# R, K and V spikes taken from the guessed membrane, keeps made by ScalarE, one comparison to verify

## The diff under test

VectorE takes the spikes of R, K and V (1.0 or 0) from the guess in place of the keeps, and ScalarE makes the keeps out of them (0.5 - 0.5 * spike), one activation for each of the three. The three scans of half A run in a row, and `z_norm(B)` comes behind the third. One comparison of the scanned membrane with the spikes replaces the pair that made spikes and compared them with the keeps. The spikes are 1.0 and not 0.5, so the factors in the product of K and V and in y go. `rescan` and `keeps` go; the output layer has their work in line, its keep now waited for ahead of `meanwhile`.

```diff
@@ -222,7 +222,7 @@
             raw_done mid_done
             attT_done proj_ps resn_done xT_ps hi_done lo_done router_ps scores_done lead_done tanh_done top_done comb_done
             z_done zT_ps zT_done rkv_ps rkv_filled rkv_copied y_done wo_ps x1n_done x1T_ps x1T_done lif1_ps f_filled
-            spiked kept lif2_ps d_filled g_ps x2b_done wrong_found proved redone_f redone_ps redone_d chain""".split()
+            rkv_spiked rkv_kept spiked kept lif2_ps d_filled g_ps x2b_done wrong_found proved redone_f redone_ps redone_d chain""".split()
         of_half = [namedtuple("HalfSignals", half_signals)(*[sem(f"{n}_{h}") for n in half_signals])
                    for h in range(HALVES)]
         experts_loaded = [sem(f"experts_loaded{g}") for g in range(GROUPS)]
@@ -816,6 +816,13 @@
                            rkv_in[:, k, end - LEAD_B * LONG:end].rearrange("p (s r) -> p r s", r=LONG), ACT.Copy)\
                     .then_inc(of_half[A].rkv_copied, 1)
 
+            def rkv_keep_of(h):
+
+                for c in range(RKV):
+                    act.wait_ge(of_half[h].rkv_spiked, c + 1)
+                    activation(rkv_keep[:, c, h * HN + 1:(h + 1) * HN + 1], rkv_spike[:, c, span(h)], ACT.Copy,
+                               scale=-HALF, bias=HALF).then_inc(of_half[h].rkv_kept, 1)
+
             def ffn_fill(h):
                 to = of_half[h]
                 act.wait_ge(to.x1T_ps, 1)
@@ -854,12 +861,14 @@
                          (2, 0): lambda: rkv_copy(A, 0), (3, 0): lambda: rkv_copy(A, 1), (4, 0): lambda: rkv_copy(A, 2),
                          5: lambda: [rkv_lead(k) for k in range(RKV)]})
             copy_sum(B1, acc)
+            rkv_keep_of(A)
             z_features(B)
             rkv_fill(B)
             read_count(IN_FRONT, A)
             for k in range(RKV):
                 rkv_copy(B, k)
             ffn_fill(A)
+            rkv_keep_of(B)
             read_count(IN_FRONT, B)
             ffn_fill(B)
             ffn_keep(A)
@@ -973,7 +982,7 @@
                 count = count_of(IN_FRONT, h)
                 with pool.If(count > 0):
                     pool.wait_ge(of_half[h].y_done, 1)
-                    run(rkv, h, HALF)
+                    run(rkv, h, 1.0)
                     gated_sum(h)
                 pool.drain().then_inc(of_half[h].proved, 1)
 
@@ -991,8 +1000,6 @@
 
                 start = h * HN
                 g.tensor_tensor(kv_spike[:, span(h)], rkv_spike[:, 1, span(h)], rkv_spike[:, 2, span(h)], ALU.mult)
-                pool.drain()
-                g.tensor_scalar(kv_spike[:, span(h)], kv_spike[:, span(h)], 1.0 / (HALF * HALF), None, ALU.mult)
                 if h == A:
                     g.memset(redo_h[:], 0.0)
                 else:
@@ -1007,8 +1014,6 @@
                     g.tensor_copy(redo_h[:], h_state[:, now])
                     pool.drain()
                 g.tensor_tensor(y_fm[:, span(h)], rkv_spike[:, 0, span(h)], h_state[:, span(h)], ALU.mult)
-                pool.drain()
-                g.tensor_scalar(y_fm[:, span(h)], y_fm[:, span(h)], 1.0 / HALF, None, ALU.mult)
                 pool.drain()
 
             def x2_with_bias(h):
@@ -1288,12 +1293,17 @@
                     pass
 
             def keep_of(layer, u, h, c):
-                to = layer.keep[:, c, h * HN + 1:(h + 1) * HN + 1]
-                if layer is rkv:
-                    seg = SHORT if h == A else LONG
-                    return v.tensor_scalar(to.rearrange("p (s r) -> p s r", r=seg),
-                                           rkv_guess[h][:, c].rearrange("p r s -> p s r"), V_TH, HALF, ALU.is_lt, ALU.mult)
-                return v.tensor_scalar(to, u[:, c, span(h)], V_TH, HALF, ALU.is_lt, ALU.mult)
+                return v.tensor_scalar(layer.keep[:, c, h * HN + 1:(h + 1) * HN + 1], u[:, c, span(h)], V_TH, HALF,
+                                       ALU.is_lt, ALU.mult)
+
+            def rkv_spikes(h):
+
+                seg = SHORT if h == A else LONG
+                for c in range(RKV):
+                    v.tensor_scalar(rkv_spike[:, c, span(h)].rearrange("p (s r) -> p s r", r=seg),
+                                    rkv_guess[h][:, c].rearrange("p r s -> p s r"), V_TH, None, ALU.is_ge)\
+                        .then_inc(of_half[h].rkv_spiked, 1)
+                    meanwhile()
 
             def scan(layer, h, c):
                 start = layer.u[:, c, HN - 1:HN] if h else 0.0
@@ -1301,27 +1311,6 @@
                 return v.tensor_tensor_scan(layer.u[:, c, span(h)], layer.keep[:, c, span(h)],
                                             layer.x[:, c, first:first + HN], start, ALU.mult, ALU.add)
 
-            def keeps(layer, h):
-
-                kept = []
-                for c in range(layer.u.shape[1]):
-                    kept.append(st.did(keep_of(layer, layer.u, h, c)))
-                    meanwhile()
-                return kept
-
-            def rescan(layer, h, kept, between=nothing):
-
-                if h == B:
-
-                    dve.wait_ge(of_half[A].proved, layer.check + 1)
-                for c, step in enumerate(kept):
-                    if c and c == len(kept) - 1:
-                        between()
-                    st.settle(step)
-                    ins = st.did(scan(layer, h, c))
-                    meanwhile()
-                st.settle(ins)
-
             def count_room(layer, h):
 
                 if check_no(layer.check, h):
@@ -1346,21 +1335,31 @@
             def z_norm(h):
                 normalise(ln_z, lambda j: z_tok[:, j], lambda j: moe_out[0][:, j], tiles_of(h), of_half[h].z_done, h)
 
-            def rkv_check(h, kept, between=nothing):
+            def rkv_check(h, between=nothing):
+
                 dve.wait_ge(of_half[h].rkv_copied, 2 * RKV if h == A else RKV)
-                rescan(rkv, h, kept, between)
+                if h == B:
+
+                    dve.wait_ge(of_half[A].proved, IN_FRONT + 1)
+                for c in range(RKV):
+                    dve.wait_ge(of_half[h].rkv_kept, c + 1)
+                    scanned = st.did(scan(rkv, h, c))
+                    meanwhile()
+                between()
                 count_room(rkv, h)
-                check(rkv, h, mismatch[:, 0:RKV])
-                st.did(v.scalar_tensor_tensor(kv_spike[:, span(h)], rkv_spike[:, 1, span(h)], 1.0 / (HALF * HALF),
-                                              rkv_spike[:, 2, span(h)], ALU.mult, ALU.mult))
+                st.settle(scanned)
+                v.scalar_tensor_tensor(mismatch[:, 0:RKV], rkv_u[:, :, span(h)], V_TH, rkv_spike[:, :, span(h)],
+                                       ALU.is_ge, ALU.not_equal).then_inc(of_half[h].wrong_found, 1)
+                meanwhile()
+                st.did(v.tensor_tensor(kv_spike[:, span(h)], rkv_spike[:, 1, span(h)], rkv_spike[:, 2, span(h)], ALU.mult))
                 meanwhile()
                 st.settle()
                 start = h_state[:, HN - 1:HN] if h else 0.0
                 st.did(v.tensor_tensor_scan(h_state[:, span(h)], h_decay[:], kv_spike[:, span(h)], start, ALU.mult, ALU.add))
                 meanwhile()
                 st.settle()
-                v.scalar_tensor_tensor(y_fm[:, span(h)], rkv_spike[:, 0, span(h)], 1.0 / HALF, h_state[:, span(h)],
-                                       ALU.mult, ALU.mult).then_inc(of_half[h].y_done, 1)
+                v.tensor_tensor(y_fm[:, span(h)], rkv_spike[:, 0, span(h)], h_state[:, span(h)], ALU.mult)\
+                    .then_inc(of_half[h].y_done, 1)
 
             def x1_stats(h):
                 dve.wait_ge(of_half[h].wo_ps, 1)
@@ -1404,7 +1403,14 @@
                                                   d_u[:, 0, HN - 1:HN] if h else 0.0, ALU.mult, ALU.add))
                 meanwhile()
                 st.settle(ins)
-                rescan(out, h, keeps(out, h))
+                st.settle(st.did(keep_of(out, d_u, h, 0)))
+                meanwhile()
+                if h == B:
+
+                    dve.wait_ge(of_half[A].proved, BEHIND + 1)
+                ins = st.did(scan(out, h, 0))
+                meanwhile()
+                st.settle(ins)
                 check(out, h, mismatch[:, FCH:FCH + 1])
 
             def g_stats(h):
@@ -1440,11 +1446,10 @@
             weigh(A1, E - 1)
             z_stats(A)
             rkv_a = rkv_segments(A, SHORT)
-            kept_a = []
 
             def rkv_a_end():
                 go_on(rkv_a)
-                kept_a.extend(keeps(rkv, A))
+                rkv_spikes(A)
 
             mixture(B1, {(0, 1): lambda: z_norm(A),
                          1: lambda: go_on(rkv_a, 7),
@@ -1452,7 +1457,7 @@
                          **{e: lambda: go_on(rkv_a, 4) for e in range(2, E - 1)}, E - 1: rkv_a_end})
             weigh(B1, E - 1)
             z_stats(B)
-            rkv_check(A, kept_a, lambda: z_norm(B))
+            rkv_check(A, lambda: z_norm(B))
             rkv_b = rkv_segments(B, LONG)
             go_on(rkv_b, 6)
```

(3 more changed lines are left out.)

## The program it belongs to

```python
def lif_step(v, x_t):
    v = v + (x_t - v) * TAU_INV            # 0.5
    s = spike(v - V_TH)                    # 1.0 where v >= 1.0
    v = v * (1.0 - s)
    return (v, s)

def step(carry, inp):
    h, vr, vk, vv = carry
    r_in, k_in, v_in = inp
    vr, r = lif_step(vr, r_in)
    vk, k = lif_step(vk, k_in)
    vv, v = lif_step(vv, v_in)
    h = h * DECAY + k * v
    y = r * h
    return ((h, vr, vk, vv), y)

x1 = layernorm(residual + yT @ Wo, ln1_g, ln1_b)
s1 = lif_scan(x1 @ W1 + b1)                # 512 wide
ffn_out = lif_scan(s1 @ W2 + b2)
return layernorm(x1 + ffn_out, ln2_g, ln2_b)
```

## The kernel as it stood

| | |
|---|---|
| time, median of 3 runs | 188.77 us (188.49 to 189.06) |
| profiled execution, its own time | 188.58 us |
| its span, slowest core (core 3) | 186.8 us |
| span of the 8 cores | 186.3 to 186.8 us |
| mean granted TensorE clock, cores | 0.943 to 0.963 |
| PE busy | 157.5 us (84%), dummy products among it |
| DVE (VectorE) busy | 145.0 us (78%) |
| ACT (ScalarE) busy | 68.6 us (37%) |
| POOL (GpSimd) busy | 28.0 us (15%) |
| chain that ended last | PE 56%, DVE 32%, issue 4%, ACT 3%, POOL 3% |

### One profiled run, no edit

The page is one execution under the profiler, slowest core; times in us unless marked ns, Lnnn a source line. Parts: engine busy times, 40 slices in busy tenths (PEclk is TensorE's granted clock), DMA queues, the critical chain, the costliest instruction groups (busy, mean ns, idle before and its releaser), DMA issues.

```text
span 186.8 us, 3211 instructions; the slowest of 8 cores (186.3 to 186.8 us)
## 1 busy us (share of the span) xinstructions
PE 157.5 (84%) x1037; PEld 122.7 (66%) x1037; DVE 145.0 (78%) x581; ACT 68.6 (37%) x191; POOL 28.0 (15%) x59
## 2 busy tenths in 40 slices
PE   7999999999899998865047882499789999999994
PEld 2667769999799984433012442135479977899993
DVE  0696598666769898978999989999997896637663
ACT  3259334332566640427000146100235543453330
POOL 4325940710200003030000210002100001200000
PEclk9999999999999999999858999559999999999999
DMA  5799100000000000000000000000000000000000
GB/s 95 222 340 311 64 2 0 0 5 0 4 0 2 0 4 0 0 2 0 2 0 0 0 4 0 2 0 0 0 4 2 2 0 5 0 28 4 0 0 28
DMA packets 2817, 5.27 MB, mean 28 GB/s; under 512 B 368, under 2 KB 1648, under 8 KB 2672
## 3 DMA queue, kind: packets, MB, share of 16 engines
q1 hardware_dynamic: 2800, 5.06, 9.0%
HBM read 4.80 MB, written 0.26 MB: 27 GB/s over the span
## 4 chain that ended last, share of the span: by engine, by line
PE 56%; DVE 32%; issue 4%; ACT 3%; POOL 3%; POOLq 1%; DVEq 0%
PE down_bank L441 12%; DVE seg_v L1272 8%; PE down_bank L332 6%; DVE warm_u L1262 4%; DVE experts_f L1262 3%; PE up_a L320 3%; PE up_b L320 3%; PE up_b L322 3%; PE up_b L321 3%; PE up_a L321 3%; PE up_a L322 3%; PE side L464 3%; DVE hidden L1193 2%; PE side L326 2%; PE side L396 2%
## 5 line engine op out<-in xcount | busy, mean ns | idle before, releaser
L332 PE MATMUL down_bank<-warmer 128*128 128x512 bf16 x128 | 36.0, 428 | 10.5 <-DVE experts_f L1262 9.2
L441 PE MATMUL down_bank<-down_w,hidden 128*128 128x128 f32 x240 | 32.1, 277 | 0.7 <-DVE hidden L1193 0.4
L332 PEld LDWEIGHTS down_bank<-warmer 128*128 128x128 bf16 x128 | 13.1, 107 | 26.7 <-DVE experts_f L1262 9.6
L441 PEld LDWEIGHTS down_bank<-down_w,hidden 128*128 128x128 f32 x240 | 29.4, 191 | 1.3 <-issue 1.1
L722 ACT ACTIVATE silu<-up_a 128x256 f32<-128x256 f32 x32 | 12.3, 385 | 23.8 <-PE up_a L322 18.9
L1272 DVE SCALAR_TENSOR_TENSOR seg_v<-warm_u 128x64 f32<-128x64 f32 (+2 forms) x88 | 19.2, 223 | 1.3
L320 PE MATMUL up_a<-x_hi,experts_lo 128*128 128x256 f32 x56 | 18.9, 337 | 1.0 <-DVE hidden L1193 1.0
L320 PE MATMUL up_b<-x_hi,experts_lo 128*128 128x256 f32 x64 | 18.5, 289 | 0.0
L322 PE MATMUL up_b<-x_lo,experts_hi 128*128 128x256 f32 x64 | 18.0, 281 | 0.0
L321 PE MATMUL up_b<-x_hi,experts_hi 128*128 128x256 f32 x64 | 17.9, 280 | 0.0
L1193 DVE TENSOR_TENSOR hidden<-silu,up_a 128x256 f32<-128x256 f32 x32 | 13.3, 416 | 5.3 <-ACT silu L722 5.2
(11 more groups left out here) (241 smaller groups left out, 295.6 us busy)
## 6 DMA issues: line engine op xcount, KB each, us to landing
experts_f<-in_experts SPq DMA_DIRECT2D x4, 512.0 KB, 9.8
down_w<-in_down SPq DMA_DIRECT2D x1, 1024.0 KB, 11.5
x_tok<-in_x SPq DMA_DIRECT2D x1, 256.0 KB, 3.5
attn_w<-in_attn_w SPq DMA_DIRECT2D x1, 256.0 KB, 4.5
rkvo_w<-in_rkvo SPq DMA_DIRECT2D x1, 256.0 KB, 10.6
lif_w<-in_lif_w SPq DMA_DIRECT2D x1, 256.0 KB, 10.8
lif_f<-in_lif_w SPq DMA_DIRECT2D x1, 256.0 KB, 11.6
out_x<-moe_out SPq DMA_DIRECT2D x2, 128.0 KB, 1.9
```

What stands on the lines that cost most here:

```text
L332: mm(bank[:], warmer[:, 0:P], warmer[:], start=True, stop=True)
L441: last = mm(down_bank[:, at * C:(at + 1) * C], hidden[:, e % 2, c, j * P:(j + 1) * P], down_w[:, e, c], start=(c == 0), stop=(c == CHUNKS ...
```

## Expected

Around both checks, latency chains through VectorE, not its busy sum, set the end. Terms +0.2 - 0.3 + 0.27 + 0.1 made about +0.2 us, part perhaps given back; forecast 188.9 us, range 188.3 to 189.5.

## On the chip

The edit hardly moved the run time (+0.34%).

| | before | after |
|---|---|---|
| time, median of 14 runs each | 188.75 us (188.36 to 189.44) | 189.22 us (189.02 to 190.83) |
| profiled execution, its own time | 188.58 us | 189.13 us |
| its span, slowest core (core 3 in both) | 186.8 us | 187.3 us |
| DVE busy | 145.0 us | 144.7 us |
| ACT busy | 68.6 us | 70.9 us |

The changed kernel takes 1.0034 times the time of the kernel before (95% interval 1.0018 to 1.0049): it is slower, by 0.2 to 0.5%. VectorE has 0.3 us less to do and yet stands on more of the chain.

The account below looks back on a forecast made before the run.

Parts of the forecast that it names:

- waiting for the output layer's keep: Output layer's check: its keep, waited for ahead of the other chain's step, was to cost 0.1 us.
- Half A, the term that missed: From scans to z_norm(B): three scans delay it 0.1 us; if scans slow GpSimd's rstd, the third slows it further; taken +0.2 us.
- Half B, gain and return: R, K, V check: one comparison brings y 0.3 us earlier; the other chain's lost step returns as a pair, +0.27 us.
- the six keeps on ScalarE: ScalarE makes them where it is idle at both checks, so they are hidden and cost nothing.
- the earlier end of VectorE's check of half A: It brings nothing: half B's products and, behind them on ScalarE, half A's proving count run from z_norm(B).
- a step that half B's chain might gain: Interleaved chains: a step gained by half B's chain may give back part of the about +0.2 us; no size given.
- the way to 189.5 us: Strongest way to slower: third scan holds GpSimd back in full, lost step isn't returned, PE's clock falls in a longer wait.
- Within 0.3%: Whole kernel's time: the outcome of no change beyond 0.3%, chance 0.70, against faster 0.14 and slower 0.16.

## Looking back

### Why the time rose by 0.34% where 0.1% was forecast

**The main cause, which the prediction did not have.** The largest part of the loss is a side effect of the length of VectorE's instruction stream. The change made the stream one instruction shorter ahead of the feed-forward check of half B, so that the first scan of that check became instruction number 610. Something costs 0.37 us ahead of number 610. Before the change that number was the wait for ScalarE's f_keep, which lasts anyway; now it is the scan behind the wait, and the scan starts 1.13 us behind the start of f_keep in place of 0.76. Four kernels show that it goes with the number: one more instruction on VectorE, early or late, took the gap away (0.76 us in both), one less in the kernel before brought it in (1.13 us, and 189.33 us against 188.87, ratio 1.0043), and with two more ahead it stood before the gate product that was then number 610 (0.66 us idle in place of 0.29). With a late memset as the only edit the stretch from z of half B to the end fell from 112.31 to 112.07 us. That is less than 0.37, because TensorE's dummy products then end last ahead of the count of half B. These shares come from the stretches of one profiled execution each, as medians of eight cores; the times alone hardly tell the two kernels apart (1.0023, 1.0001 to 1.0046, with the late memset; 1.0034, 1.0018 to 1.0049, without).

What the engine does at number 610 stays open, but the traces show that instructions are loaded there. In each of the eight kernels, on all eight cores, the DMA queue that carries instructions (q14) moves one block of 8192 bytes, and only one, between 147 and 151 us. Where number 610 is the wait for f_keep, the block starts 0.55 to 0.86 us behind the end of f_keep; where it is the scan, 1.13 to 1.44 us behind it, at least 0.62 us behind the start of the scan; where it is the gate product, at least 0.64 us behind the start of that product. So the block moves with number 610. As it starts behind the gap, the gap is not the wait for this block. The Trainium skill, page "Runtime: NRT & Kernel Launch", section "Instruction fetch mechanics", says that a sequencer loads its instructions in blocks by a queue of its own and that the crossing of a block is mostly hidden. A crossing at 610 would fit the block that the traces show, and it was hidden where VectorE waited for ScalarE there anyway (0.76 us). That the crossing is what takes the 0.37 us elsewhere is not shown.

**The second cause: the order of a wait in the output layer.** The prediction put 0.1 us on waiting for the output layer's keep ahead of the interleaved step. It measured 0.13 us in half A (0.47 us from keep to scan in place of 0.34). In half B, where there is no interleaved step, the new order took 0.33 us in place of 0.40. With the old order put back beside the late memsets the stretch fell from 112.07 to 111.93 us and the kernel took 188.79 us against 188.79, ratio 1.0003 (0.9991 to 1.0014). These two causes are 0.38 of the 0.44 us that the stretch grew by (111.87 to 112.31 us), and with both undone no slowdown is left that the times show. TensorE's clock had no part in it: the mean granted clock of the cores was 0.943 to 0.963 before and 0.943 to 0.964 after.

**Half A, the term that missed.** Half A's check has the layer norm of z of half B in it, whose rstd GpSimd works out while VectorE scans. The prediction took +0.2 us: 0.1 us because three scans in a row would end behind the rstd, and the rest because the third scan might slow GpSimd further. Both failed. From the first scan to the layer norm it is 1.78 us, before 1.79: the scans start 0.58 us apart, so VectorE comes free as the rstd ends. And the rstd takes 0.99 us with scans beside the whole of it, as it did with scans beside its first half: the third scan adds nothing. In both kernels a scan is running as the rstd starts; whether that one makes it slower than the 0.73 us elsewhere stays open. Putting the layer norm behind the third scan was worth nothing either way (from the statistics of z of half B to those of x1 of half A 8.84 and 8.83 us).

**Half B, gain and return.** The prediction said that the single comparison brings the output y of the recurrence 0.3 us earlier, and that the step of the other chain that it no longer hides comes back as a pair at 0.27 us. The statistics of x1 behind y were 0.26 us earlier (6.49 to 6.23 us), with a comparison of 0.96 us where 0.95 was estimated, and 0.25 us came back (10.21 to 10.46). With the comparison split in two again, the second stretch was 10.20 us. So this part, the core of the change, is about zero: a dependent chain that is stepped in the gaps of another one needs the gaps, and an instruction that is taken out takes one away.

**Off the path.** The prediction gave no cost to the six keeps on ScalarE and no gain to the earlier end of VectorE's check of half A. Both held: ScalarE has 2.3 us more busy time, and no stretch moved by it.

**The sum.** The prediction's terms, +0.2 - 0.3 + 0.27 + 0.1, make +0.27 us, which it called about 0.2; its 188.9 us is only 0.13 above the 188.77 known then, as a step that half B's chain might gain was to give part back. No stretch shows such a gain (18.39 us before, 18.40 after from x1 of A to the first R, K, V scan of B). Half A was too high by 0.2, the other terms were right to 0.04, and together they measured about +0.12 us. The position in the stream was missing. So the time of 189.22 us lies in the range (188.3 to 189.5) partly by luck: most of the rise came from what was not in the sum, and not by the way to 189.5 us that the prediction named, which had GpSimd held back and a lower clock; neither happened. "Within 0.3%" was given 0.70, and the ratio of 1.0034 lies just outside it.

### What to carry to other kernels

When a chain has another chain interleaved in its gaps, price an instruction that is removed by what the other chain loses, not by its own duration alone. Where there is a filler, issue it before the wait for a result. And when a kernel of this length changes by a few tenths of a microsecond, look for one unexplained gap in front of an instruction whose releaser had long reported, and move the stream by one instruction before you blame the edit: here that gave back 0.24 of 0.44 us.

### What the runs showed of the hardware that was not expected

- A gap of 0.37 us ahead of number 610 in VectorE's instruction stream, the same on all eight cores, whether a scan or a gate product stands there. Where the wait for f_keep stood there, no time was lost (0.76 us from f_keep to the scan and not 1.13). A block of 8192 bytes of instructions is loaded at the same place and moves with it.
- With a tile of 4 bytes per partition declared ahead of the others the mixture of experts behind it took 27.60 us and not 27.52, with the same instructions in the same order, and 8 bytes did the same (27.60). A tile declared behind all others cost nothing (27.52), nor did one of 1536 bytes at the early place (27.52). Which tile's address matters was not tried.
- A tensor_scalar of 768 elements from fp32 to bf16 took 0.69 us with input and output both in three runs, and 0.95 us with three runs in and one out.
